# A band one column narrower, four tiles to a bank, and the maxima's rows issued by SyncE

### What is the reference?

```python
scores = jnp.einsum('bhid,bhjd->bhij', qh, kh)
rel = jnp.clip(pos[None, :] - pos[:, None], -K, K) + K          # K = 64
bias_r = jnp.einsum('bhid,rd->bhir', qh, rel_pe)                # 129 columns r
bias = jnp.take_along_axis(bias_r, jnp.broadcast_to(rel[None, None], (b, h, l, l)), axis=-1)
attn = jax.nn.softmax(scores + bias, axis=-1)
```

### What does the change do?

The table, the triangle, the bias tiles in SBUF and the stored rows have 128 columns instead of 129. A PSUM bank then takes four bias tiles, so the 16 tiles make four groups (before seven, of 3, 3, 2, 2, 2, 2, 2), at places 11 to 14. The four transfers of the maxima's rows are issued by SyncE instead of GpSimd: in steps with a projection between items 1 and 2, in others ahead of the bias stores.

```diff
-        bias_sb = sb("bias_sb", [P, 2, HI // 2, NREL], F32)
+        bias_sb = sb("bias_sb", [P, 2, HI // 2, P], F32)
-        rel_ops = sb("rel_ops", [KROWS, NREL], BF16)
+        rel_ops = sb("rel_ops", [KROWS, P], BF16)
...
-        E_AT = spread([1, 1, 2, 2, 1], 11)
-        E_SIZES = [3, 3, 2, 2, 2, 2, 2]
+        E_AT = spread([1, 1, 1, 1], 11)
+        E_SIZES = [4, 4, 4, 4]
...
+            def store_maxima(s):
+                sp.wait_ge(S("mrow_ev"), s.G + 2)
+                line = opsq[KROWS:KMAX, s.p1q].rearrange("r h l -> r (h l)")
+                for r in range(2):
+                    sp.dma_start(line[r:r + 1, CLIP:QH * L - CLIP].rearrange("r (n l) -> r n l", l=P),
+                                 mrow[r * HI:(r + 1) * HI - 1]).then_inc(S(f"mrow{s.p1q}"), 16)
+                for to, part in ((slice(QH * L - CLIP, QH * L), slice(0, CLIP)), (slice(0, CLIP), slice(CLIP, P))):
+                    sp.dma_start(line[:, to], mrow[HI - 1:2 * HI:HI, part]).then_inc(S(f"mrow{s.p1q}"), 16)
...
                     for c in range(3):
-
+                        if c == 2 and s.p1:
+                            store_maxima(s)
                         X, k = ITEM_X[c], (c + s.mt) % 2
...
+                elif s.p1:
+                    store_maxima(s)
                 if s.p0:
...
-                        sp.dma_start(bias_d[s.p0q % 2, hs].rearrange("h p c -> p h c")[:, :, 0:NREL],
+                        sp.dma_start(bias_d[s.p0q % 2, hs].rearrange("h p c -> p h c")[:, :, 0:P],
                                      bias_sb[:, half]).then_inc(S(f"bias_out{half}"), 16)
...
-            def store_maxima(s):
-                pool.wait_ge(S("mrow_ev"), s.G + 2)
...
             def emit(s):
                 if s.proj:
                     for c in range(3):
-                        if c == 2 and s.p1:
-                            store_maxima(s)
                         split_low(s, c)
                 spread_rows(s)
                 if s.oproj:
-                    store_attention(s, (2, 3))
-                if s.p1 and not s.proj:
-                    store_maxima(s)
-                if s.oproj:
-                    store_attention(s, (4, 5))
+                    store_attention(s, (2, 3, 4, 5))
...
-                        mm = pe.matmul(bank[to, c * NREL:(c + 1) * NREL], q[:, h * L + rows.start:h * L + rows.stop],
+                        mm = pe.matmul(bank[to, c * P:(c + 1) * P], q[:, h * L + rows.start:h * L + rows.stop],
                                        rel_ops[:], start=True, stop=True)
...
-                    e = FB[(FILL_E + g) % 3][:, c * NREL:(c + 1) * NREL]
+                    e = FB[(FILL_E + g) % 3][:, c * P:(c + 1) * P]
```

More of the change, by code:

```diff
@@ L125, in build @@
         swap = sb("swap", [P, P], F32)
-        tri = sb("tri", [P, NREL], F32)
+        tri = sb("tri", [P, P], F32)
         before = sb("before", [P, P], BF16)
@@ L130, in build @@
         relp = sb("relp", [HD, 3, NREL], BF16)
-        rel_ops = sb("rel_ops", [KROWS, NREL], BF16)
+        rel_ops = sb("rel_ops", [KROWS, P], BF16)
+        assert NREL == P + 1
         dump = sb("dump", [P, 2, 2 * P], BF16)
@@ L247, in build @@
         FILLS = FILL_E + len(E_SIZES)
-        assert FILLS % 3 == 0 and E_ENDS[-1] == HI and max(E_SIZES) * NREL <= 512
+        assert FILLS % 3 == 0 and E_ENDS[-1] == HI and max(E_SIZES) * P <= 512
         PV_LAST_AT, OT_AT, TURN_AT, NORM_AT = 1, 2, 4, 5
@@ L414, in _ @@
                     g = g0 + k * step
-                    sp.dma_start(rel_ops[g * HD:(g + 1) * HD, :], relp[:, part, :]).then_inc(S("rel_in"), 16)
+                    sp.dma_start(rel_ops[g * HD:(g + 1) * HD, :], relp[:, part, 0:P]).then_inc(S("rel_in"), 16)
             sp.wait_ge(S("bias_zeroed"), 16 * len(BIAS_RUNS))
+            def store_maxima(s):
[6 more added lines that the diff above has]
+                    sp.dma_start(line[:, to], mrow[HI - 1:2 * HI:HI, part]).then_inc(S(f"mrow{s.p1q}"), 16)
             def emit(s):
@@ L543, in _ @@
             g.affine_select(out=tri[:], in_=tri[:], compare_op=ALU.is_ge, fill=0.0, base=P - 1,
-                            pattern=[[-1, NREL]], channel_multiplier=-1).then_inc(S("tri_done"), 1)
+                            pattern=[[-1, P]], channel_multiplier=-1).then_inc(S("tri_done"), 1)
             g.memset(zeros, 0.0).then_inc(S("zeros_done"), 1)
```

### Where does the old version spend its time?

One profiled execution on the slowest core, in us unless ns is written; L12 is line 12 of the kernel. 1 busy time (PEld: TensorE's weight loads), 2 busy tenths in 40 slices (PEclk: granted clock), 3 DMA queues, 4 the chain that ended last, 5 costly groups with the idle time before them and its releaser, 6 DMA issues.

```text
span 2255.6 us, 46652 instructions
## 1 busy us (share of the span) xinstructions
PE 1902.3 (84%) x13780; PEld 1225.6 (54%) x13781; DVE 1608.0 (71%) x5834; ACT 892.8 (40%) x1939; POOL 731.3 (32%) x1044
## 2 busy tenths in 40 slices
PE   5722999999999999998999999999996788887666
PEld 5721555555555555555555555555553566665444
DVE  4559878878888788887888888788872233334666
ACT  1100344444444444444444454444443333342222
POOL 2220122322223322233222332223332444445664
PEclk9985999999999999999999999999999899999998
DMA  7644989888888888888889898898863544446887
GB/s 236 208 175 126 261 221 242 249 225 234 223 241 240 239 236 222 244 245 235 238 220 247 238 243 238 223 248 242 228 175 112 156 127 132 126 131 182 248 255 232
DMA packets 504958, 481.57 MB, mean 214 GB/s; under 512 B 42912, under 2 KB 474288, under 8 KB 504768
## 3 DMA queue, kind: packets, MB, share of 16 engines
q1 hardware_dynamic: 448640, 407.95, 64.3%
q0 software_dynamic: 28448, 44.76, 7.4%
q10 hardware_dynamic: 27680, 26.52, 3.8%
HBM read 278.64 MB, written 199.89 MB: 212 GB/s over the span
## 4 chain that ended last, share of the span: by engine, by line
PE 55%; DVE 19%; DMA 9%; issue 9%; POOL 3%; SPq 2%; ACT 1%; ACTq 1%; DVEq 0%; POOLq 0%
PE bank L755 9%; PE bank L781 7%; PE bank L727 7%; PE bank L888 6%; DVE dump L1282 5%; DMA xT<-xn_cols 4%; DMA opsq<-mrow 4%; PE bank L731 3%; PE bank L899 3%; DVE mrest L1281 3%; PE bank L804 2%; DVE x L1303 2%; DVE bias_sb L1294 2%; PE bank L813 2%; PE bank L730 2%
## 5 line engine op out<-in xcount | busy, mean ns | idle before, releaser
L1029 ACT ACTIVATE probs<-bank 128x512 f32<-128x512 f32 x1024 | 607.0, 596 | 787.1 <-PE bank L731 775.3
L1281 DVE TENSOR_REDUCE mrest<-bank 128x1 f32<-128x256 f32 x1024 | 430.7, 421 | 169.7 <-PE bank L755 126.8
L1282 DVE CUSTOM_DVE_ANT_0 dump<-bank,arena 128x256 bf16<-128x256 f32 x1024 | 424.2, 414 | 0.0
L755 PE MATMUL bank<-opsk,opsq 96*128 96x128 bf16 (+4 forms) x3072 | 369.8, 262 | 13.2 <-DVE mwin L1282 12.2
L727 PE MATMUL bank<-ident,arena 128*128 128x128 f32 x1536 | 352.0, 283 | 0.9 <-ACT probs L1029 0.9
L1294 DVE SCALAR_TENSOR_TENSOR bias_sb<-tri,bank 128x129 f32<-128x129 f32 x1024 | 286.1, 347 | 59.3 <-PE bank L770 58.0
L564 POOL TENSOR_TENSOR parts<-x,parts 128x512 bf16<-128x512 f32 x96 | 111.4, 1160 | 661.5 <-DVE parts L1305 661.1
L727 PEld LDWEIGHTS bank<-ident,arena 128*128 128x128 f32 x1536 | 192.6, 141 | 205.6 <-issue 110.5
L755 PEld LDWEIGHTS bank<-opsk,opsq 96*128 96x128 bf16 (+1 forms) x3072 | 194.9, 101 | 177.9 <-issue 112.2
L730 PE MATMUL bank<-opsq,opsk 98*128 98x64 bf16 (+3 forms) x1024 | 281.4, 275 | 0.0
L731 PE MATMUL bank<-opsq,opsk 98*128 98x448 bf16 (+3 forms) x1024 | 279.6, 273 | 0.0
(11 more groups left out here) (145 smaller groups left out, 2785.3 us busy)
## 6 DMA issues: line engine op xcount, KB each, us to landing
arena<-bias_rows SPq DMA_DIRECT2D x128, 768.0 KB, 9.0
bias_rows<-bias_sb SPq DMA_DIRECT2D x128, 516.0 KB
opsk<-qk_parts SPq DMA_DIRECT2D x128, 384.0 KB, 7.9
qk_parts<-parts SPq DMA_DIRECT2D x96, 384.0 KB
qk_parts<-parts SPq DMA_DIRECT2D x96, 256.0 KB
opsq<-qk_parts SPq DMA_DIRECT2D x64, 384.0 KB, 6.8
expert_out<-arena SPq DMA_DIRECT2D x144, 128.0 KB
arena<-bias_rows SPq DMA_DIRECT2D x256, 64.0 KB, 8.7
```

Source lines behind the costliest of these rows:

```text
L755: mm = pe.matmul(bank[to, c0:c0 + m], q[:, h, rows], k[:, X, h, j0:j0 + m], start=True, stop=True)
L1029: a.activation(probs[:, J % 2, h], ST[un % 2][:, :], ACT.Exp).then_inc(S("exp_done"), 1)
L1281: v.tensor_reduce(mrest[:, un:un + 1], FB[un % 3][:, EPITCH:L], AX.X, ALU.max)
L1282: v.tensor_tensor_reduce(dump[:, un % 2, 0:EPITCH], FB[un % 3][:, 0:EPITCH], win[:, s.p1q, window_at(un), 0:EPITCH], 1.0, -3.4028234663852 ...
```

### How fast was the old version?

| | before |
|---|---|
| time, median of 3 | 2275.7 us (2272.14 to 2283.1) |
| profiled execution: time / span | 2257.3 / 2255.6 us |
| busy: TensorE, VectorE, ScalarE, GpSimd | 84%, 71%, 40%, 32% |
| in 230 to 1710 us (the attention): TensorE, VectorE busy | 1376.47, 1228.71 us of 1480 |
| same stretch: granted clock of TensorE, DMA share, rate | 0.99, 0.85, 232 GB/s |
| bias evacuations (VectorE, 128 x 129) | 1024, mean 347 ns, 286.1 us |
| bias matmuls (TensorE) | 1088, mean 225 ns |
| rows of the maxima, from issue to landing | 2.2 us median, 4.6 us at most |

### What did the forecast say?

It took TensorE to set the end mostly, VectorE for stretches. Terms 2 + 24 + 20 - 16 = 30 us gained; with VectorE nearly as loaded it counted two thirds, 20 us: 2256 us, between 2222 and 2296.

### What happened to the run time?

The edit cost 2.7% of the run time.

The kernel became slower: 2337.89 us (median of 4, 2329.2 to 2347.25) against 2276.18 us of the kernel before, run on the same chip; ratio 1.0269, 95% interval 1.0228 to 1.031. That is 61.7 us more. The profiled execution took 2347.25 us, its span is 2345.5 us (before 2255.6), and the mean granted clock of TensorE over the span fell from 0.964 to 0.936. These two executions lie 90 us apart, so sums read from the two traces are larger than the 61.7 us between the medians.

A forecast was written before the change was run, and what follows sets the result against it.

The forecast's parts named there:

- The dropped column: Bias evacuations in the attention loop shrink by 1/129, about 2 us in all, and the bias matmuls by less.
- Half of TensorE's 48.3 us of waiting for VectorE: Before bias matmuls: with four groups only the last reuses a bank VectorE must empty; minus 24 us.
- 20 us are gained where GpSimd had put two stores of the attention output first: Output-projecting step: SyncE is free to issue the maxima's rows; 20 of TensorE's 35.2 us wait gained.
- In projecting steps the rows wait in SyncE's queue: Query and key projection steps: rows behind item 1's 640 KB, half a microsecond in 32 steps, 16 us lost.
- The strongest way to the other side: Rows land 2.5 us late behind the parts in 32 projecting steps: 80 us against 46 gained, 2310 us; slower: 0.23.

### Why was the prediction wrong?

It forecast 2256 us, 20 us faster; measured were 2337.89 us, 61.7 us slower.

**The main cause.** In the steps that also project queries and keys, SyncE issues the maxima's rows behind the last store of item 1, the second of the projection's three items. It begins 1.9 us after ScalarE has copied the maxima out and needs 3.15 us for the four issues, so TensorE can start on them only 6.1 us after the copy (4.9 before), while TensorE, freed of its wait for VectorE, is there after about 3.1 us. It idles 3.0 us at the start of every second step, and behind that the granted clock was at 0.50 for 3 us or more in 29 of 29 steps looked at. Over 60 steps TensorE idled 35.8 us more than before, and the same matmuls, at the lower clock, kept it busy 48.9 us longer. With SyncE's order changed alone, the rows ahead of item 1's stores and nothing else altered, the wait fell to 1.2 us, the clock fell in 2 of 29 steps, the busy time was back at 1310.7 us (1311.2 before), and the ratio to the kernel before went from 1.0269 to 0.987.

Point by point:

- *The dropped column is worth about 2 us.* Right in being small: all bias evacuations on VectorE went from 286.1 us (347 ns each) to 281.1 us (346 ns).
- *Half of TensorE's 48.3 us of waiting for VectorE is gained.* This step failed. The wait went, but nothing was gained: with the narrower band in four groups, and GpSimd still issuing the rows, the kernel took 25 us more than before. In the kernel before, the last row landed 4.7 us after the copy and TensorE started at 4.9 us, just when VectorE let it go; its idle time ahead of the rows was 0.00 us in the median. Two waits ended together, and removing the first left the second, 1.7 us. TensorE's idle time over 60 steps hardly changed (97.0 and 103.5 us), but the clock now fell behind 22 of 29 of those waits (5 before), and the same matmuls took 30.9 us longer. The list of waits had charged the time to the wait that stood first in program order; the second was hidden behind it.
- *20 us are gained where GpSimd had put two stores of the attention output first.* This step held: behind the steps without a projection TensorE no longer waits (0.00 us in all 29 such steps; 18.5 us in all before).
- *In projecting steps the rows wait in SyncE's queue behind item 1's 640 KB, half a microsecond, 16 us in all.* This step failed in size and in mechanism. The wait was 3.0 us, some 94 us over the 29 steps. (The item's three stores are 384, 256 and 128 KB, 768 in all.) The queue was not the reason: in the wait the DMA engines were busy 0.13 of the time, and TensorE started 1.09 us after SyncE's last issue. The issues themselves were left out of the sum: 3.15 us for four on SyncE, 2.07 us on GpSimd. So was the 0.5 us by which SyncE starts later (1.88 against 1.41 us after the copy), which is also issuing time, that of item 1's last part.
- *The clock.* The forecast had no term for it, and that left out the larger part of the loss: over 60 steps the matmuls took TensorE 1360.1 us instead of 1311.2, at a mean granted clock of 0.95 instead of 0.99. In the six kernels measured, this busy time goes with the mean clock: 1311 us at 0.99 (twice), 1333 at 0.97, 1340 and 1342 at 0.96, 1360 at 0.95.
- *The strongest way to the other side*, named as rows 2.5 us late in all projecting steps and 2310 us, was what happened, with 3.0 us and made larger by the clock. Its reason, the parts in the queue, was not the one.

A further wait comes with the groups. In all four kernels with four groups, 4 to 6 of 15 loads of xT, the next batch's input, took over 9.5 us, in the two with seven groups none did (at most 9.0 and 7.7 us); TensorE waited 20.3 us for them in the change, 1.4 us before. Why they are late was not tried, and no run shows what they cost by themselves; the kernel that is faster than before has four of them too. The narrower band and the grouping were not separated either.

The Trainium skill, page "DMA: Bandwidth & Descriptors", section "Issuing engine by pattern", sends simple loads and stores to Sync and calls that path generally faster. This case's trace does not agree for these small rows as far as issuing goes: 3.15 us against 2.07 us for the same four.

Its section "Issuing engines are not separate DMA queues" says that issuing from several engines at once saves only the sequencer's issue time, which is usually small beside the transfer. Here issuing is the larger share: 3.15 us of issuing, 1.09 us from the last issue to TensorE's start.

### What carries over to other kernels?

Before counting a wait as gained, look at what the same engine would meet next and when that is ready: here the rows landed at the very moment at which the removed wait ended, and that took the whole gain. When a small urgent transfer moves to a queue that runs in program order, count the issues ahead of it and its own issues in microseconds from the moment its data is ready; one place in that order was worth 4% of the kernel. And an idle time of TensorE costs more than its length where the granted clock falls behind it.

### What did the runs show of the hardware?

Four small transfers of 3.8 and 0.2 KB took SyncE 3.15 us to issue, 1.80 for the two larger and 1.31 for the two smaller, behind item 1's stores and ahead of them alike; GpSimd took 2.07 us.

The clock fell more often behind longer idle times. Behind a median of 3.0 us without a matmul (29 of 29 steps of the change) it went to 0.50; behind medians of 1.7 and 2.0 us, in the two kernels with four groups and GpSimd's rows in the projecting steps, it did so in about three quarters (22 of 29, 23 of 29); behind 1.2 us in 2 of 29 with the rows ahead of item 1, but in 17 of 29 with seven groups and the rows issued by SyncE, where TensorE had also waited for VectorE shortly before. So the length of the last idle time does not settle it: with four groups and all rows issued by GpSimd, the clock fell behind 1.57 us in one step and held behind 1.93 us in another. The Trainium skill, page "TensorE: Matmul & The Clock Gate", section "What's actually happening", calls the throttled state the default and says that activity releases it; the trace agrees, with 0.50 from 1014 to 1017 us under full work and 1.00 from 1018 us on.
